# Two PSUM banks instead of three for the row broadcast of a selective scan, and other banks for the layer-norm sums

## The diff under test

The broadcast of B and C uses banks 2 and 3 in turn, where it used 2, 3 and 6 in turn. The layer-norm sums go to banks 6 and 0, where they went to 0 and 1.

```diff
@@ ln_stats
+                P.bank_wait(6)
                 P.bank_wait(0)
-                P.bank_wait(1)
                 for c in range(8):
-                    t_mm(pb[0][0:1, 0:BLK], ones_b[:, :], xcb[:, c, :],
+                    t_mm(pb[6][0:1, 0:BLK], ones_b[:, :], xcb[:, c, :],
                          c == 0, c == 7)
                 for c in range(8):
-                    t_mm(pb[1][0:1, 0:BLK], ones_b[:, :], xsqb[:, c, :],
+                    t_mm(pb[0][0:1, 0:BLK], ones_b[:, :], xsqb[:, c, :],
                          c == 0, c == 7, inc="st" if c == 7 else None)
                 P.wait("scalar", "st")
                 P.emit("scalar", lambda e, sl=sl: e.copy(
-                    out=s1row[:, sl], in_=pb[0][0:1, 0:BLK]))
+                    out=s1row[:, sl], in_=pb[6][0:1, 0:BLK]))
                 P.emit("scalar", lambda e, sl=sl: e.copy(
-                    out=s2row[:, sl], in_=pb[1][0:1, 0:BLK]), inc="ss")
+                    out=s2row[:, sl], in_=pb[0][0:1, 0:BLK]), inc="ss")
+                P.bank_set(6, "ss")
                 P.bank_set(0, "ss")
-                P.bank_set(1, "ss")
@@ mamba_apply
-                rbk = (2, 3, 6)
-                rix = 0
                 for n in range(16):
                     for si, (src, dst) in enumerate(((bmt, Brep), (cmt, Crep))):
                         for b2 in range(2):
-                            bk = rbk[rix % 3]
-                            rix += 1
+                            bk = 2 + b2
                             P.bank_wait(bk)
                             bank = pb[bk]
                             t_mm(bank[:, :], selr_sb[:, n, :],
```

## The computation

```python
x = x + 0.5 * ffn(layernorm(x))          # layer 0, Fourier mixing
x = x + mamba(layernorm(x))              # layer 0, selective scan
x = x + 0.5 * ffn(layernorm(x))
x = x + 0.5 * rwkv(layernorm(x))         # layer 1
x = x + window_attention(layernorm(x))
x = x + 0.5 * rwkv(layernorm(x))

# inside mamba, for each channel e (2048), state n (16) and time t (2048):
delta = softplus(x @ wd1.T @ wd2.T + wd2_b)
Bm, Cm = x @ wb.T, x @ wc.T              # (t, n): the same for every channel
h[e, n] = exp(delta[t, e] * A[e, n]) * h[e, n] + delta[t, e] * x[t, e] * Bm[t, n]
y[t, e] = sum_n h[e, n] * Cm[t, n]
```

## The kernel as it stood

| | us |
|---|---|
| time, median of 2 runs | 6024.18 (5972.22 to 6076.14) |
| the profiled execution | 5915.74 |
| its span on the slowest core | 5914.1 |
| VectorE busy (L1331, the scan, alone) | 2960.3 (1200.1) |
| TensorE busy | 2611.3 |
| ScalarE busy (L1232, the cast of B and C, alone) | 1448.5 (63.0) |
| TensorE matmuls of the layer-norm sums | 131.1 |

### Profiler output for the unedited kernel

The page is one execution under the profiler, slowest core; times in us unless marked ns, Lnnn a source line. Parts: engine busy times, 40 slices in busy tenths (PEclk is TensorE's granted clock), DMA queues, the critical chain, the costliest instruction groups (busy, mean ns, idle before and its releaser), DMA issues.

```text
span 5914.1 us, 37475 instructions; the slowest of 8 cores (5889.5 to 5914.1 us)
## 1 busy us (share of the span) xinstructions
PE 2611.3 (44%) x9858; PEld 978.8 (17%) x9858; DVE 2960.3 (50%) x3720; ACT 1448.5 (24%) x2194; POOL 12.5 (0%) x18
## 2 busy tenths in 40 slices
PE   1294463562222223222222178263544387881435
PEld 0142110220000000000000033021211144440112
DVE  1200114559999996999999611311342223322243
ACT  1010110253333334333333211101212144440212
POOL 0000000000000000000000000000000000000000
PEclk8597755875555555555555589586777576675768
DMA  3302312200000000000000232415112400005411
GB/s 92 114 9 105 120 51 100 71 33 7 9 9 7 9 9 6 9 7 9 9 7 11 49 83 102 140 57 156 43 57 100 86 15 16 1 15 199 100 57 43
DMA packets 171217, 314.16 MB, mean 53 GB/s; under 512 B 28789, under 2 KB 38005, under 8 KB 170246
## 3 DMA queue, kind: packets, MB, share of 16 engines
q1 hardware_dynamic: 156374, 277.56, 13.5%
q0 software_dynamic: 14640, 34.21, 3.5%
HBM read 257.54 MB, written 88.08 MB: 58 GB/s over the span
## 4 chain that ended last, share of the span: by engine, by line
DVE 35%; PE 34%; DMA 15%; issue 10%; ACT 5%; DVEq 1%; ACTq 0%; SPq 0%; POOLq 0%
PE pb L233 33%; DVE arena L1331 20%; DVE arena L1340 5%; DMA xblk<-scr_x 3%; ACT arena L338 1%; DMA scr_x<-arena 1%; DVEq L68 1%; DVE arena L491 1%; DVE arena L1320 1%; DMA arena<-scr_x 1%; DMA scr_x<-xblk 1%; PE ptrb L960 1%; DVE arena L744 1%; DVE arena L665 1%; DVE arena L748 1%
## 5 line engine op out<-in xcount | busy, mean ns | idle before, releaser
L1331 DVE TENSOR_TENSOR_SCAN arena<-arena,hcar 128x1024 bf16<-128x1024 f32 x512 | 1200.1, 2344 | 0.1
L233 PE MATMUL pb<-arena,idn_sb 128*128 128x512 bf16 x1024 | 517.9, 609 | 1472.8 <-DVE arena L1340 1472.8
L233 PE MATMUL pb<-arena 128*128 128x512 bf16 (+2 forms) x3584 | 783.8, 372 | 375.3 <-DVE arena L753 234.9
L233 PE MATMUL pb<-xnbf,arena 128*128 128x512 bf16 (+1 forms) x3072 | 590.6, 354 | 376.0 <-DMA arena<-L_outwT 69.8
L233 PEld LDWEIGHTS pb<-arena 128*128 128x128 bf16 (+1 forms) x3584 | 363.2, 102 | 792.6 <-issue 440.7
L1309 ACT ACTIVATE arena<-xblk,Aneg 128x1024 f32<-128x1024 f32 x256 | 293.9, 1148 | 679.7 <-DVE arena L1331 679.7
L1309 ACT ACTIVATE arena<-arena,Aneg 128x1024 f32<-128x1024 f32 x256 | 293.7, 1148 | 661.7 <-DVE arena L1331 658.5
L233 PEld LDWEIGHTS pb<-xnbf,arena 128*128 128x128 bf16 x3072 | 300.4, 100 | 666.2 <-issue 420.9
L233 PEld LDWEIGHTS pb<-arena,idn_sb 128*128 128x128 bf16 x1024 | 69.9, 104 | 1920.9 <-issue 1920.9
L1340 DVE TENSOR_TENSOR arena<-arena 128x1024 bf16<-128x1024 bf16 x512 | 351.1, 686 | 7.0 <-DVE arena L1331 0.5
L233 PE MATMUL pb<-arena,ones_b 128*1 128x512 bf16 x384 | 131.1, 517 | 366.8 <-ACT arena L338 366.8
(11 more groups left out here) (152 smaller groups left out, 2483.4 us busy)
## 6 DMA issues: line engine op xcount, KB each, us to landing
xblk<-scr_x SPq DMA_DIRECT2D x32, 2048.0 KB
arena<-scr_x SPq DMA_DIRECT2D x24, 2048.0 KB
scr_x<-arena SPq DMA_DIRECT2D x12, 2048.0 KB
scr_x<-xblk SPq DMA_DIRECT2D x12, 2048.0 KB
arena<-x_in SPq DMA_DIRECT2D x8, 2048.0 KB
xblk<-x_in SPq DMA_DIRECT2D x4, 2048.0 KB
arena<-scr_M SPq DMA_DIRECT2D x4, 2048.0 KB
scr_x<-arena SPq DMA_DIRECT2D x16, 512.0 KB
```

Source lines behind the costliest of these rows:

```text
L233: return e.matmul(out=out, lhsT=lhsT, rhs=rhs, start=start, stop=stop)
L1331: P.emit("vector", lambda e, ET=ET, n=n: e.tensor_tensor_scan(out=hbufB[n % 2][:, :], data0=AbarB[n % 2][:, :], data1=bbufB[n % 2][:, :], ...
```

## Measured

The kernel now needs 0.63% more time.

The changed kernel took 5998.17 us in the median of 43 runs (5941.12 to 6109.24), the kernel before 5964.61 us in the median of 42 (5909.56 to 6128.58). The ratio is 1.0063 with a 95% interval of 1.0037 to 1.0088: slower, by 22 to 52 us (the ends of the interval times 5964.61).

What follows compares the result with a forecast made beforehand. The prediction took the B and C broadcasts, filled by ScalarE casts, to lie on the path setting the end. It added 26 to 29 us for the casts and 0 for the layer-norm sums, and forecast 6045 us, range 5945 to 6105 us.

Steps and rivals of the forecast that it cites:

- one bank's round: Broadcast of B and C: matmul 0.58, gap 0.09, cast 0.585 to 0.652, gap 0.14; 1.40 to 1.46 us for two casts.
- The upper ends: Broadcast of B and C, with a cast of 0.652 us: a round of 1.46 us, 0.73 us each, 29 us added.
- The step that failed: Whole kernel: earlier times, 5972 to 6076 us, scatter by more than the added time and mostly set the range; 6045 us.
- this sum: Broadcasts of B and C: 0.20 to 0.23 us more for each of 128 casts, 26 to 29 us or 0.45%.
- The chance of 0.92: Whole kernel: the chance given to a time within 2%, beside 0.03 for faster and 0.05 for slower.
- That the layer-norm sums lose nothing by their new banks: Layer-norm sums in banks 6 and 0: each waits for its block's square on ScalarE, the banks are long free; 0 us.
- The strongest case for a clear slowdown: Broadcasts of B and C: matmul and cast stop overlapping, 1.46 us per cast, 123 us added, 6147 us; slower given 0.05.
- The step that the clock couldn't fall: Broadcasts of B and C: TensorE's clock is already at its lower level, 0.50, so it can't fall further.

## Looking back

### Why the prediction was right or wrong

The main cause of the slowdown is the loss of the third PSUM bank in the broadcast of B and C. A bank is held for 1.40 us (matmul 0.58, handover 0.09, cast 0.585, handover 0.14; a handover runs from the end of one engine's work to the start of the other's); two banks therefore give ScalarE a cast every 0.70 us, where three let it run at its own pace of 0.49 us. With the ring of two put in alone, the two broadcasts took 49.86 and 48.29 us against 36.69 and 35.20 before, 26.26 us together; in the kernel with the whole change it is 26.25 us.

The mechanism and its size were right. The prediction took one bank's round, 1.40 to 1.46 us, divided it by the two banks, and set that against a cast every 0.50 us with three banks: 26 to 29 us over the 128 casts. The trace has 1.40 and 26.25. The upper ends came from a cast of 0.652 us. That length belongs to casts that queue one behind the other, and it isn't the cast's own cost: with four banks the recorded lengths grow to 1.15 us while the 64 casts still take 31.5 us. Once ScalarE waits for each pair of matmuls, the casts take 0.585 us.

The step that failed is the last one, from this sum to the time and what it says. The prediction held that the times before (5972 to 6076 us) scatter by more than the sum, and wrote 6045 us: 20.8 us or 0.35% above the 6024.18 us it started from, where its own sum asked for 26 to 29 us and at least 6050. It gave no reason for the smaller rise, and it let the scatter of single times, not the sum, set the range and the chances. The runs showed a slowdown of 22 to 52 us, clear of the scatter, which averages out over 43 and 42 runs; 26.25 us of it are the two broadcasts. No term of the sum went the other way, so slower by about 26 us should have been the statement. The chance of 0.92 for a time within 2% holds with 0.63%, but says nothing of the direction.

That 5998.17 us lies between the 5945 and 6105 us of the prediction is luck more than merit. The 6024.18 us it started from was the median of two runs, 59.6 us above the 5964.61 us of 42, which is more than twice the change; the range was wide enough to hold that.

That the layer-norm sums lose nothing by their new banks was right. With them alone the broadcasts took 36.68 and 35.21 us, and all 24 blocks still waited last for ScalarE's square of the block. The ratio alone (1.0014, 0.9966 to 1.0061) couldn't have shown it.

The strongest case for a clear slowdown, matmul and cast no longer overlapping, would have cost 123 us by the prediction. It didn't come, but the kernel with a single bank shows what it is: a cast every 1.40 us, broadcasts longer by 114.87 us, and about 120 us in the whole time (6037.21 against 5916.88 us, the lowest of each). The overlap across two banks is what the change keeps. The Trainium skill, PSUM — Partial Sum Buffer, section Summary: rules for kernel authors, says to read PSUM in another bank than the one a running matmul writes. No run here reads a bank while a matmul writes it; what they show is the price when a single bank makes the two take turns, 1.40 us a cast against 0.70 with two.

The step that the clock couldn't fall was right for the broadcast, at 0.50 in every window there. The profiled execution was 99.6 us longer than the one before, and 73.4 us of that came behind the broadcasts, at clocks of 0.80 and 0.78 where the other had 0.93. Nothing shows that it is the change's. In the same execution core 4 took 3536.5 us behind the broadcasts and the slowest core, core 2, 3627.0; the cores of the kernel before took 3537.8 to 3553.6. The kernel with only the layer-norm banks moved also lost 55 us there (3608.5 against 3553.6), and the kernel with the ring of two alone lost 78 us ahead of the first broadcast, at a clock of 0.67 against 0.74. What goes with the loss is a granted clock of 0.81 in stretches that run at 1.00 otherwise: on all eight cores in the profile of the whole change, on cores 4 to 7 alone with either part of the change alone and with the kernel that went round two and then four banks, and on none in the kernel before and in the kernel with a single bank. Why it comes in one execution and not in the next stays open.

Whether the measured 0.63% hides a cost beside the 0.44% of the broadcasts shows in the executions in which no core's mean clock was under 0.639. The kernel before took 5916.88 to 5920.0 us in 7 such executions of 23, the changed kernel 5941.12 to 5948.43 in 7 of 44, the ring of two alone 5944.14 to 5947.86 in 4 of 12, and the layer-norm banks alone 5918.1 to 5922.91 in 4 of 12. By their medians that is 27.6, 28.1 and 1.1 us more than before, so about 1 us is left beside the broadcasts. The rest of the 0.63% comes from executions with a lower clock. Whether the change makes these more frequent, 7 of 44 against 7 of 23 are too few to tell.

### What to carry to other kernels

For a train of matmul and eviction (the copy that empties a bank) through a ring of banks, add up one bank's round (matmul, handover, eviction, handover) and divide by the number of banks: the larger of that and the evicting engine's own pace is the time of one step. Here it is 1.40 us with one bank and 1.40 / 2 = 0.70 with two; with three, 1.40 / 3 = 0.47 is less than ScalarE's 0.49, so the third bank was worth 26 us, and a fourth made the train of casts no shorter (31.51 against 31.45 us). Take the eviction's length from a place where it doesn't queue. When all terms of a sum have one sign, say so, however small it is beside the scatter of single runs, and carry the whole sum into the forecast.

### What the runs showed of the hardware that wasn't expected

A cast of 128x512 from PSUM has 585 ns in the trace when it stands free, 652 ns in the queue behind three banks, and up to 1150 ns behind four, yet 64 of them take 31.45 us with three banks and 31.51 with four, one every 0.49 us. So the recorded length of a queued cast isn't what it costs; the pace of the train is. With two banks the casts of a pair still start 0.49 us apart (1.08 us for two, less 0.585). At the clock of 0.50 the first two matmuls of a broadcast stand 0.43 us apart (1.01 us for two, less 0.58). The Trainium skill, TensorE: Matmul & The Clock Gate, section Wait — 56ns, not 53.3ns?, gives 426.7 ns from start to start for 512 columns at 1.2 GHz, and the trace agrees with its 0.43. So TensorE could feed a cast every 0.43 us even at its lower clock, and ScalarE is the limit once banks are free.

In the six profiled executions a granted clock of 0.81 stands on all four cores of a die or on none of them: on both dies once, on one die (cores 4 to 7) three times, on neither twice. In the output projection it meant 77 matmuls in 20 us where 1.00 gave 94.
